# Attention opening rearranged, and stacked operands copied in two halves of eight heads by two issuing engines

### What does this kernel compute?

```python
q = (query @ Wq.T + bq).reshape(n, s, H, d).transpose(0, 2, 1, 3)     # H = 16, d = 8
k = (key @ Wk.T + bk).reshape(n, t, H, d).transpose(0, 2, 1, 3)
v = (value @ Wv.T + bv).reshape(n, t, H, d).transpose(0, 2, 1, 3)
att = jnp.einsum('bhsd,bhtd->bhst', q, k) / jnp.sqrt(jnp.float32(d))
att = jnp.where(pad_mask == 0, jnp.float32(-1000000000.0), att)
att = jnp.where(subsq_mask == 0, jnp.float32(-1000000000.0), att)
prob = jax.nn.softmax(att, axis=-1)
out = jnp.einsum('bhst,bhtd->bhsd', prob, v)
```

### Which lines change?

The features of queries and keys are ordered so that heads 0 to 7 lie on 64 rows and heads 8 to 15 on the other 64. Each of the nine copies becomes two, one for each half, and SP and GpSimd issue them in turn (except for the second batch's first queries and the second layer's keys, which SP copies alone). A score waits for the half of its head. In the opening, GpSimd issues its copies before it clears the other stacks, which it does partly in eight pieces; VectorE fills `VR`, `V0` and `V1` in place of GpSimd; the last clear of `VR` covers 9 columns instead of 128; the masks' transposes run between slots; and the second batch's query split moves from slot -6 to slot 0.

```diff
-SP_COPIES, POOL_COPIES = (0, 1), (2,)
+HALF = H // 2
...
-START_QUERIES1, START_KEYS1, START_WEIGHTS = (-6, 0), (-1, 0), (2, 0)
+START_MASKS, START_QUERIES1, START_KEYS1, START_WEIGHTS = (-5, 0), (0, 0), (2, 0), (3, 0)
...
+        def by_pool(k, part, other):
+
+            return k not in (SP_Q0[1], SP_K1) and (part + other + on_q_side(k)) % 2 == 1
+
+        def wait_stacked(e, k, half):
+            n = sum(by_pool(k, part, other) for part in range(3) for other in range(3))
+            e.wait_ge(stacked[half][k], 16 * (9 - n))
             if n:
-                e.wait_ge(stacked_by_pool[k], 16 * n)
+                e.wait_ge(stacked_by_pool[half][k], 16 * n)
...
+            rows, heads = slice(64 * half, 64 * half + 64), slice(HALF * half, HALF * half + HALF)
...
-                dst, src = lambda at: stack[at:STACK:PITCH, b, :, :], lambda i: parts[:, k % 4, i, :]
+                dst, src = lambda at: stack[at:STACK:PITCH, b, heads, :], lambda i: parts[rows, k % 4, i, :]
             for part in which:
 
                 e.wait_ge(hi_ready if part == 0 else split_ready, k + 1)
-                for other in others:
-                    at = part * 3 + other if q_side else other * 3 + part
-                    e.dma_start(dst(at), src(part)).then_inc((stacked_by_pool if others == POOL_COPIES else stacked)[k], 16)
+                for other in range(3):
+                    if by_pool(k, part, other) == pool_side:
+                        at = part * 3 + other if q_side else other * 3 + part
+                        e.dma_start(dst(at), src(part)).then_inc((stacked_by_pool if pool_side else stacked)[half][k], 16)
+
+        def self_copies(b, pool_side):
+
+            q, k = SP_SELF + 2 * b, SP_SELF + 2 * b + 1
+            return [[(q, 0, (0,), pool_side), (q, 1, (0,), pool_side)],
+                    [(q, 0, (1, 2), pool_side), (k, 0, (0,), pool_side)],
+                    [(k, 0, (1, 2), pool_side), (q, 1, (1, 2), pool_side), (k, 1, range(3), pool_side)]]
...
@@ SP, opening
-            sp.wait_ge(ones_ready, 1)
-            sp.wait_ge(pool_fills, FILL_KS1)
...
+            sp.wait_ge(ones_ready, 1)
+            ones_rows(KS[STACK:TOP, K0_AT:K0_AT + K0_N], H, B * SC)
+            sp.wait_ge(stack_fill, 16)
             sp.wait_ge(pool_fills, FILL_QA1)
-            stack_dmas(sp, SP_Q0[1], range(3))
+            for half in range(2):
+                stack_dmas(sp, SP_Q0[1], half, range(3))
+            sp.wait_ge(pool_fills, FILL_KS1)
+            ones_rows(KS[STACK:TOP, 0:K0_AT], H, S)
...
@@ GpSimd, opening
             zero_rows(KS[:, K0_AT:K0_AT + K0_N])
             zero_rows(QA[:, 0:H * S])
 
-            pool.wait_ge(rows_ready[T_CROSS0], 1)
-            zero_rows(QA[:, H * S:])
             pool.wait_ge(pool_fills, fills[0])
-            fill(VR[:, :, :, :], 0.0)
...
+            for k in (SP_K0, SP_Q0[0]):
+                for half in range(2):
+                    stack_dmas(pool, k, half, range(3), True)
+            zero_rows_in_pieces(QA[:, H * S:])
             pool.wait_ge(pool_fills, fills[0])
             zero_rows(K1f[:, :])
             pool.wait_ge(pool_fills, fills[0])
-            zero_rows(KS[:, 0:K0_AT])
-            zero_rows(KS[:, K0_AT + K0_N:])
+            zero_rows_in_pieces(KS[:, 0:K0_AT])
+            zero_rows_in_pieces(KS[:, K0_AT + K0_N:])
...
@@ TensorE, s_job
-                if g == hh == k == 0:
-                    wait_stacked(pe, q_split(layer, b))
+                if h % HALF == k == 0:
+                    wait_stacked(pe, q_split(layer, b), h // HALF)
+                    if layer == CROSS0 and b == 0:
+                        wait_stacked(pe, SP_K0, h // HALF)
                     if layer == SELF:
-                        wait_stacked(pe, SP_SELF + 2 * b + 1)
+                        wait_stacked(pe, SP_SELF + 2 * b + 1, h // HALF)
...
@@ VectorE, opening
             nc.vector.tensor_copy(ident_b[:, :], ident).then_inc(consts_cast, 1)
+            link(nc.vector.memset(VR[:, :, :, :], 0.0))
+            for i in range(4):
+                nc.vector.memset(VR[KR * i:KR * i + KR, :, :, KR * i + HD], 1.0)
+            nc.vector.memset(V0[:, :, :, HD], 1.0)
+            link(nc.vector.memset(V1[:, :, :, HD], 1.0))
             next(second)
...
-            dve.wait_ge(pool_fills, FILL_V)
...
             for i in range(4):
-                nc.vector.memset(V1R[KR * i:KR * i + OVER, :, :, :], 0.0)
-                last = nc.vector.memset(VR[KR * i:KR * i + OVER, :, :, :], 0.0)
+                rows, cols = slice(KR * i, KR * i + OVER), slice(KR * i, KR * i + HD + 1)
+                nc.vector.memset(V1R[rows, :, :, :], 0.0)
+                last = nc.vector.memset(VR[rows, :, :, cols], 0.0)
             last.then_inc(ctx_v, 1)
```

More of the change, by code:

```diff
@@ L319, in build @@
         mask_ready, maskt_mm, maskt_ready = sem("mask_ready"), sem("maskt_mm"), sem("maskt_ready")
-        stacked = sems("stacked", N_SPLITS)
-        stacked_by_pool = sems("stacked_by_pool", N_SPLITS)
+        stacked = [sems(f"stacked_{half}", N_SPLITS) for half in range(2)]
+        stacked_by_pool = [sems(f"stacked_by_pool_{half}", N_SPLITS) for half in range(2)]
         var_ready = sems("var_ready", 5)
@@ L389, in q_split, with on_q_side @@
             return (SP_Q0[b], SP_SELF + 2 * b, SP_Q1 + b)[layer]
[L391 to L397, removed]
+        def on_q_side(k):
+            return k in SP_Q0 or k >= SP_Q1 or SP_SELF <= k and k % 2 == 0
+        def by_pool(k, part, other):
+            return k not in (SP_Q0[1], SP_K1) and (part + other + on_q_side(k)) % 2 == 1
@@ L398, in wait_stacked, with stack_dmas @@
+        def wait_stacked(e, k, half):
+            n = sum(by_pool(k, part, other) for part in range(3) for other in range(3))
+            e.wait_ge(stacked[half][k], 16 * (9 - n))
             if n:
-                e.wait_ge(stacked_by_pool[k], 16 * n)
-        def stack_dmas(e, k, which, others=range(3)):
+                e.wait_ge(stacked_by_pool[half][k], 16 * n)
+        def stack_dmas(e, k, half, which, pool_side=False):
+            q_side = on_q_side(k)
+            rows, heads = slice(64 * half, 64 * half + 64), slice(HALF * half, HALF * half + HALF)
@@ L403, in stack_dmas @@
             if k == SP_K0:
-                dst, src, q_side = lambda at: K0[at:STACK:PITCH, :, :], lambda i: parts[:, k % 4, i, 0:B * SC], False
+                dst, src = lambda at: K0[at:STACK:PITCH, heads, :], lambda i: parts[rows, k % 4, i, 0:B * SC]
             elif k == SP_K1:
-                dst, src, q_side = lambda at: K1[at:STACK:PITCH, :, :], lambda i: parts[0:KV * HD, k % 4, i, 0:B * SC], False
+                dst, src = lambda at: K1[at:STACK:PITCH, :, :], lambda i: parts[0:KV * HD, k % 4, i, 0:B * SC]
@@ L407, in stack_dmas @@
             else:
-                q_side = k < SP_SELF or k >= SP_Q1 or k % 2 == 0
                 b = SP_Q0.index(k) if k < SP_SELF else k - SP_Q1 if k >= SP_Q1 else (k - SP_SELF) // 2
                 stack = QAv if q_side else KSv
-                dst, src = lambda at: stack[at:STACK:PITCH, b, :, :], lambda i: parts[:, k % 4, i, :]
+                dst, src = lambda at: stack[at:STACK:PITCH, b, heads, :], lambda i: parts[rows, k % 4, i, :]
             for part in which:
                 e.wait_ge(hi_ready if part == 0 else split_ready, k + 1)
-                for other in others:
-                    at = part * 3 + other if q_side else other * 3 + part
-                    e.dma_start(dst(at), src(part)).then_inc((stacked_by_pool if others == POOL_COPIES else stacked)[k], 16)
+                for other in range(3):
+                    if by_pool(k, part, other) == pool_side:
+                        at = part * 3 + other if q_side else other * 3 + part
+                        e.dma_start(dst(at), src(part)).then_inc((stacked_by_pool if pool_side else stacked)[half][k], 16)
@@ L485, in build @@
         TAIL_BANK, GT_BANK = 5, 7
-        FILL_K0, FILL_QA0, FILL_QA1, FILL_VR = range(1, 5)
-        FILL_V, FILL_K1, FILL_KS0, FILL_KS1, FILL_W_TAIL, FILL_TAIL, FILL_VS, FILL_ALL = range(FILL_VR + 5, FILL_VR + 13)
+        FILL_K0, FILL_QA0, FILL_QA1, FILL_K1, FILL_KS0, FILL_KS1, FILL_W_TAIL, FILL_TAIL, FILL_VS, FILL_ALL = range(1, 11)
+        PIECES = 8
         @block.sync
@@ L504, in _, with ones_rows @@
             sp.wait_ge(pool_fills, FILL_K0)
-            stack_dmas(sp, SP_K0, range(3))
+            for half in range(2):
+                stack_dmas(sp, SP_K0, half, range(3))
             sp.wait_ge(pool_fills, FILL_QA0)
-            stack_dmas(sp, SP_Q0[0], range(3))
-            sp.wait_ge(ones_ready, 1)
-            sp.wait_ge(pool_fills, FILL_KS1)
-            rest = (B * H * S - K0_AT - K0_N) // 8
-            for stack, n, w in ((KS[STACK:TOP, K0_AT:K0_AT + K0_N], H, B * SC), (KS[STACK:TOP, 0:K0_AT], H, S),
-                                (KS[STACK:TOP, K0_AT + K0_N:], 8, rest), (K1f[STACK:TOP, :], KV, B * SC)):
+            for half in range(2):
```

(82 more changed lines are left out.)

### Where does the old version spend its time?

The page is one execution under the profiler, slowest core; times in us unless marked ns, Lnnn a source line. Parts: engine busy times, 40 slices in busy tenths (PEclk is TensorE's granted clock), DMA queues, the critical chain, the costliest instruction groups (busy, mean ns, idle before and its releaser), DMA issues.

```text
span 391.8 us, 5941 instructions
## 1 busy us (share of the span) xinstructions
PE 319.8 (82%) x2146; PEld 173.1 (44%) x2172; DVE 235.2 (60%) x715; ACT 187.2 (48%) x391; POOL 37.5 (10%) x49
## 2 busy tenths in 40 slices
PE   4467889989567869999879887998986888889796
PEld 1236545544123434545534333483473344433664
DVE  6979756666158597777667013156178776853642
ACT  3140445558302666556564719408502656567330
POOL 8900000001400041000010001000100100000000
PEclk9856799999965999999999998999996899999689
DMA  7333450001600034000000000000300400000000
GB/s 217 104 92 95 124 206 4 2 4 24 195 25 1 0 102 146 3 2 3 1 3 3 2 0 2 0 2 0 104 17 4 117 9 3 3 2 0 2 27 27
DMA packets 16023, 16.42 MB, mean 42 GB/s; under 512 B 3278, under 2 KB 14651, under 8 KB 15995
## 3 DMA queue, kind: packets, MB, share of 16 engines
q1 hardware_dynamic: 13330, 13.38, 11.1%
q0 software_dynamic: 1440, 2.37, 2.4%
q10 hardware_dynamic: 1224, 0.30, 0.3%
HBM read 4.78 MB, written 0.52 MB: 14 GB/s over the span
## 4 chain that ended last, share of the span: by engine, by line
PE 52%; DVE 20%; ACT 11%; DMA 9%; issue 4%; SPq 3%; ACTq 1%; DVEq 0%
PE PS L1047 7%; PE PS L985 7%; DMA QA<-nrows 6%; DVE nmax L1359 4%; PE PS L1011 3%; PE PS L1179 3%; ACT PR L735 3%; SPq L417 3%; PE PS L1036 3%; PE PS L1251 3%; PE PS L1197 2%; PE PS L1175 2%; PE PS L946 2%; PE PS L1058 2%; PE PS L1207 2%
## 5 line engine op out<-in xcount | busy, mean ns | idle before, releaser
L1359 DVE TENSOR_REDUCE nmax<-PS 128x2 f32<-128x308 f32 (+4 forms) x256 | 113.4, 479 | 56.0 <-PE PS L989 32.5
L735 ACT ACTIVATE PR<-PS 128x512 f32<-128x512 f32 x208 | 96.0, 498 | 57.9 <-PE PS L1012 28.3
L985 PE MATMUL PS<-KS,QA 96*128 96x154 bf16 (+4 forms) x256 | 66.7, 294 | 14.1 <-DVE nmax L1359 7.3
L985 PEld LDWEIGHTS PS<-KS,QA 96*128 96x128 bf16 x256 | 27.0, 106 | 47.8 <-DVE nmax L1359 26.7
L1011 PE MATMUL PS<-QA,KS 128*128 128x384 bf16 (+3 forms) x116 | 33.5, 294 | 8.4 <-ACT PR L735 5.6
L989 PE MATMUL PS<-causal_b,ident_b 128*128 128x128 bf16 x128 | 30.2, 236 | 0.0
L1012 PE MATMUL PS<-causal_tb,ident_b 128*128 128x128 bf16 x128 | 27.9, 220 | 2.3 <-ACT PR L735 1.7
L987 PE MATMUL PS<-msk,ident_b 128*128 128x154 bf16 x128 | 25.5, 256 | 0.0
L721 ACT ACTIVATE O<-PS 128x512 f32<-128x512 f32 x24 | 14.3, 595 | 22.6 <-PE PS L1047 22.4
L1047 PE MATMUL PS<-PR,VS 128*9 128x512 f32 (+3 forms) x256 | 24.1, 449 | 1.0 <-ACT O L721 0.9
L879 ACT ACTIVATE PR<-PS 128x512 f32<-128x512 f32 x26 | 15.0, 598 | 19.3 <-PE PS L1175 9.7
(11 more groups left out here) (186 smaller groups left out, 515.9 us busy)
## 6 DMA issues: line engine op xcount, KB each, us to landing
QA<-parts SPq DMA_DIRECT2D x42, 128.0 KB
wl<-in_late SPq DMA_DIRECT2D x4, 665.5 KB, 6.6
QA<-parts POOLq DMA_DIRECT2D x12, 128.0 KB, 3.8
KS<-parts SPq DMA_DIRECT2D x12, 128.0 KB
KS<-parts POOLq DMA_DIRECT2D x6, 128.0 KB, 4.9
KS<-parts SPq DMA_DIRECT2D x9, 77.0 KB
cst<-in_consts SPq DMA_DIRECT2D x1, 552.0 KB, 5.2
X<-in_x SPq DMA_DIRECT2D x2, 256.0 KB, 4.5
```

Of the source, the lines that this page charges most:

```text
L735: nc.scalar.activation(PRv[0:rows, N % 2, head, at:at + S - q0], bank(T_BANKS[tj % 2], rows, S - q0, q0), ACT.Exp).then_inc(probs, 1)
L985: last = mm(bank(bk, P, w, w * i), q, keys, start=True, stop=layer == CROSS1)
L1359: nc.vector.tensor_reduce(nmax[:, N % 2, at:at + len(ts)], PS[:, S_BANKS[sj % 3], 0:w * len(ts)].rearrange("p (t k) -> p t k", k=w), AX.X, ...
```

### How fast was the old version?

| what | value |
|---|---|
| median of 3 runs | 394.11 us (393.66 to 394.67) |
| the profiled execution, its own time | 393.63 us |
| span of its trace | 391.8 us |
| mean granted TensorE clock | 0.913 |
| busy: TensorE, VectorE, ScalarE, GpSimd | 82%, 60%, 48%, 10% |
| first score matmul | 28.73 us |
| first transposed score | 40.51 us |

### What did the forecast say?

The prediction took VectorE, not the copies, to bound the opening. It summed 7.7 us there and 3.2 us from the self attention's wait to 10.9 us, so 383.2 us, range 377.5 to 389.5 us.

### What happened to the run time?

Faster: a run takes 1.2% less time than it did.

The changed kernel takes 390.93 us (median of 16 runs, 385.63 to 395.01) beside 393.78 us (392.09 to 395.4, 16 runs) for the kernel before. The ratio is 0.9875, with a 95% interval of 0.9843 to 0.9906: about 4.9 us less, where 10.9 us were forecast. The ratio leaves out runs over 1.5% above the fastest, which for this kernel are five of 16; the medians of all runs lie 2.85 us apart. The changed kernel scatters over 9.4 us, the kernel before over 3.3 us.

The account below looks back on a forecast made before the run.

Parts of the forecast that it names:

- In the opening VectorE bounds the kernel, not the copies.: Opening: VectorE's chain of waits runs almost unbroken until the last clear of VR ends at 27.5 us.
- the whole forecast for the opening: Opening: savings less VectorE's added fills give 8.7 us, less 1 us for GpSimd's fills: 7.7 us.
- The single sizes: Opening, VectorE: key split saves about 2.6 us, first query split some 1.8 us, clears of VR 3.5 us.
- The masks' transposes leave the path (1 us): Opening, before the first score: the masks' transposes no longer lie on the path, saving 1 us.
- I take 1 us off for GpSimd's fills, which now fall beside the first reductions.: After the first scores: GpSimd's delayed fills run beside VectorE's first reductions, costing 1 us of the opening's 8.7 us.
- The second batch's split no longer stands between the first scores and the maximum (1.8 us): Opening, VectorE: the second batch's split leaves the stretch from first scores to maximum, saving 1.8 us.
- The time after the first scores is nearly all TensorE's and should keep what is gained.: After the opening: TensorE fills nearly all the time, so the opening's gain, 7.7 us, should last.
- should halve: Self attention's key stack: half the heads, issued by two engines, halve TensorE's 6.4 us wait, 3.2 us in the sum.
- The strongest way to the other side: Opening and self stack: late copies, four splits slowed 2.6 us each by delayed fills, about 397 us; chance of slower 0.06.

### Why was the prediction half right: the opening's gain was real and did not last?

The main cause of the small outcome is a collision: the change pushes the 2.66 MB weight load from about 45 us to 57 to 64 us, and there the fifth item's maximum rows, 12 KB, travel with it for 7.12 us, TensorE waits 3.0 us for them, and the whole lead of 3.15 us is gone at 71.5 us. With the last three pieces held back until the colliding rows had landed, and nothing else changed, that lead was kept (3.26 us at the same matmul) and the kernel took 386.97 us beside 390.93 us. In the profiled execution nothing of the opening reached the end; its 2.2 us come from the self attention's shorter wait.

- "In the opening VectorE bounds the kernel, not the copies." Right. The first score came 7.7 us earlier (20.99 for 28.73 us), directly behind TensorE's projection and without a wait for a copy. That the whole forecast for the opening was also 7.7 us is chance: its sum has terms that fall behind the first score. The single sizes held: the key split's copy took 0.32 us for 3.09, the first query split's 0.43 us for 2.27, a clear of `VR` 0.12 us for 0.91. (The 0.44 us that the forecast set against the 3.09 us is a copy of 512 columns and not of 308, which made the saving a little too small.)
- "The masks' transposes leave the path (1 us)". Wrong. They left the place before the first score and now stand among the first item's scores, in the chain after: 24.91 to 25.88 us and 26.51 to 27.29 us, 1.8 us, where the chain before has 1.1 us of them.
- "I take 1 us off for GpSimd's fills, which now fall beside the first reductions." Right in kind, too small. The reductions kept their 0.48 us, but the two conversions of the first maximum took 2.52 and 0.60 us for 0.17 each, so the fills cost 2.8 us. With the clears put after that maximum, together with the held weight pieces, the conversion took 0.17 us, the first transposed score came 2.6 us earlier, and the kernel took 383.44 us for 386.97. The Trainium skill, page "SBUF — State Buffer", section "Who interferes with whom", says that among the engines only VectorE and GpSimd contend, for one shared pair of ports that is locked and not divided; by that rule some operations of VectorE stop dead and others are not touched, and this trace agrees (the reductions 0.48 us, the conversion 2.52 us in the same fills).
- A gain that the forecast did not name: the first item's maximum rows landed in 2.40 us for 3.41. In the kernel before they travelled while the second batch's query copies were being issued; in the kernel after that queue was then waiting for the split. Without this 1.0 us the lead at the first transposed score would have been 4.2 us and not 5.2.
- "The second batch's split no longer stands between the first scores and the maximum (1.8 us)". It left that place and came back on the path some slots later: 39.65 to 41.5 us, with the split of the second layer's keys behind it to 42.9 us, in the chain after. Between the first transposed score and the first item's value matmuls the kernel lost 2.4 us of its lead (5.17 to 2.78). Another 0.9 us went in these two matmuls, 1.79 us together for 0.90 before: over 45.0 to 47.4 us the granted clock was 0.50, the level of 1.2 GHz, after TensorE had stood 1.82 us for VectorE. The kernel before then lost more at its own 5.25 us transfer, so the lead was 3.15 us again at the second item. No run moved this split alone.
- "The time after the first scores is nearly all TensorE's and should keep what is gained." This is the step that failed. Each item also waits for a 12 KB transfer of its maximum's rows, and the forecast did not ask where the weight load would fall once the queue in front of it changed. The moved split (7.1 us), the doubled number of copies (6.0 us) and the rows of ones behind them (3.3 us) delay what SyncE issues next, and the load lands on another item's rows: 7.12 us, and a lead of 3.15 us lost.
- Half the heads, issued by two engines, "should halve" the self attention's wait of 6.4 us, 3.2 us in the sum. Right in kind and nearly in size: 6.4 to 3.6 us. With those later copies put back alone (and the weight load partly held) the wait was 7.4 us for 3.4.
- The strongest way to the other side named late copies and slowed splits. The contention was there, for 2.8 us, but on the conversions of the maximum, while the splits ran at full speed (0.43 us); and the copies were late, but what they cost came through the load behind them. That the time still came out below the kernel before's is owed to the later wait, by the trace, and in some of the runs perhaps to a collision that did not happen.

That the changed kernel's scatter of 9.4 us comes from the same collision is argued, not shown. Its 16 runs fall into six from 385.63 to 388.34 us and ten from 390.82 to 395.01 us, with none between; and in a run with the later copies put back, where the rows were issued 0.76 us before the last three pieces of the load instead of 0.55 us after the first of these, they landed in under 2.6 us. So a shift of about a microsecond may decide it. But only one execution of the changed kernel has a trace.

### What carries over to other kernels?

When an opening gets shorter, look at every bulk load behind it in the same in-order queue: it moves too, and a small transfer that the next stage waits for may now travel with it. Tie such a load to an event that says the small transfer has landed, not to a place in the program. Count a neighbour engine's clears against each short conversion on the path, not only against the long ones.

### What was not expected of the hardware?

- Cutting the key stack's clears into 16 pieces of 0.34 us did not let VectorE in between: the conversion took 2.52 us, to the end of the series. With the weight load held or the later copies put back it took 2.36 to 3.18 us, and each time it ended within 0.04 us of the series' end. The page of the Trainium skill named above, in its section "SBUF: two separate sides", has the lock held for one instruction; by that the conversion would wait for one piece. Here it waited for about seven.
- A copy of half the size cost SyncE as much as a whole one. After the split's end fifteen copies of 64 KB took from 41.55 to 51.53 us, 0.67 us each; in the kernel before six of 128 KB took from 34.44 to 38.34 us, 0.65 us each. Where SyncE issues all, as for the second batch's queries, halving lengthened its queue by 6.0 us. Where GpSimd issued about half, the self attention's wait fell by 2.8 us; what the halves and the second engine each bring was not measured apart.
- 12 KB beside 2 MB of weights took 7.12 us, and under 2.3 us with these pieces held back, though the rows were issued by another engine. The Trainium skill, page "DMA: Bandwidth & Descriptors", section "Issuing engines are not separate DMA queues", says that copies of all issuing engines run on the same 16 DMA engines; this trace agrees.
